# A head's value product in two stretches instead of four, in a fused transformer block

**Trace summary.** One profiled execution on the slowest core, in us unless ns is written; L12 is line 12 of the kernel. 1 busy time (PEld: TensorE's weight loads), 2 busy tenths in 40 slices (PEclk: granted clock), 3 DMA queues, 4 the chain that ended last, 5 costly groups with the idle time before them and its releaser, 6 DMA issues. The chain is left out here.

```text
span 1014.5 us, 19524 instructions
## 1 busy us (share of the span) xinstructions
PE 926.2 (91%) x6790; PEld 736.9 (73%) x6790; DVE 598.0 (59%) x1509; ACT 446.3 (44%) x1014; POOL 324.2 (32%) x647
## 2 busy tenths in 40 slices
PE   5576899999999999999999999999697999999998
PEld 2455677777776776776776776667486888888887
DVE  2746466666666666566666666663867555555555
ACT  2222455455554554554554554544441332333232
POOL 2020454454454553553553563222410110111010
PEclk9677799999999999999999999999888999999999
DMA  8000000000000000000000000002001001010002
GB/s 237 1 0 1 1 1 2 2 2 1 2 2 1 2 1 2 1 1 2 1 1 2 1 2 2 1 1 76 0 1 63 1 1 63 0 62 0 0 0 83
DMA packets 16324, 15.80 MB, mean 16 GB/s; under 512 B 5488, under 2 KB 12912, under 8 KB 16240
## 3 DMA queue, kind: packets, MB, share of 16 engines
q1 hardware_dynamic: 16240, 14.69, 4.7%
HBM read 12.59 MB, written 2.10 MB: 14 GB/s over the span
## 5 line engine op out<-in xcount | busy, mean ns | idle before, releaser
L661 ACT ACTIVATE prob<-sc 128x512 f32<-128x512 f32 (+3 forms) x384 | 185.3, 492 | 157.9 <-PE sc L553 152.7
L530 PE MATMUL mxp<-kst,qa 112*128 112x512 f32 (+2 forms) x384 | 149.7, 393 | 21.4 <-DVE pmax L773 15.0
L770 DVE CUSTOM_DVE_ANT_0 mxp<-mxp,mask_qk 128x128 f32<-128x128 f32 (+3 forms) x256 | 125.8, 491 | 72.0 <-PE mxp L531 72.0
L552 PE MATMUL sc<-qa,kst 114*128 114x512 f32 (+2 forms) x384 | 151.5, 395 | 4.1 <-ACT prob L661 0.6
L773 DVE TENSOR_REDUCE pmax<-mxp 128x1 f32<-128x512 f32 x128 | 88.5, 691 | 97.1 <-PE mxp L531 97.1
L553 PE MATMUL sc<-qb,kst 112*128 112x512 f32 (+2 forms) x384 | 134.6, 351 | 0.0
L707 POOL TENSOR_TENSOR qa<-qa,nothing 48x512 fp32r<-48x512 f32 x64 | 66.2, 1035 | 210.0 <-ACT qa L647 210.0
L531 PE MATMUL mxp<-kst,qb 112*128 112x512 f32 (+2 forms) x384 | 133.2, 353 | 0.0
L530 PEld LDWEIGHTS mxp<-kst,qa 112*128 112x128 f32 x384 | 73.9, 192 | 64.2 <-issue 51.5
L565 PE MATMUL acc<-prob,vst 128*32 128x128 f32 x2304 | 111.5, 279 | 5.6 <-ACT prob L661 5.1
L1171 DVE TENSOR_TENSOR hm<-sg,pc 128x512 f32<-128x512 f32 x64 | 43.8, 687 | 117.6 <-ACT sg L1093 117.6
(11 more groups left out here) (181 smaller groups left out, 1710.7 us busy)
## 6 DMA issues: line engine op xcount, KB each, us to landing
gu<-in_guT SPq DMA_DIRECT2D x8, 512.0 KB, 4.9
xT<-in_xT SPq DMA_DIRECT2D x4, 512.0 KB, 8.1
xin<-in_x SPq DMA_DIRECT2D x4, 512.0 KB, 11.0
dn<-in_dnT SPq DMA_DIRECT2D x8, 256.0 KB, 5.1
out_h<-h SPq DMA_DIRECT2D x4, 512.0 KB, 2.9
wkr<-in_W_krope SPq DMA_DIRECT2D x1, 512.0 KB, 5.0
wqx<-in_W_qrope SPq DMA_DIRECT2D x1, 256.0 KB, 5.3
wo<-in_W_o SPq DMA_DIRECT2D x1, 256.0 KB, 2.8
```

What stands on the lines that cost most here:

```text
L530: pe.matmul(out[:, 0:full], qa[0:ROWS, r, q], keys, start=True, stop=False)
L552: pe.matmul(out[:, left:W], kst[:, r, key], qa[:, r, q], start=True, stop=False)
L661: act.activation(prob[:, u, lo:W], sc[u % 2][:, lo:W], ACT.Exp, scale=SCALE).then_inc(exp_done, 1)
L770: dve.tensor_tensor_reduce(out=mxp[x % 2][:, 0:w], in0=mxp[x % 2][:, 0:w], in1=mask_qk[:, W - w:W], scale=1.0, scalar=LOWEST, op0=ALU.add, ...
```

**Timings so far.**

| | before |
|---|---|
| time, median of 3 | 1013.65 us |
| profiled execution, its own time | 1016.34 us |
| its span | 1014.5 us |
| TensorE (PE) busy | 926.2 us (91%) |
| VectorE (DVE) busy | 598.0 us (59%) |
| ScalarE (ACT) busy | 446.3 us (44%) |
| GpSimd (POOL) busy | 324.2 us (32%) |
| L565, the value products | 111.5 us busy, 2304 instructions, idle before them 5.6 us |
| granted TensorE clock, mean | 0.958 |

**Task.**

```python
q = jnp.concatenate([q_content, q_rope], axis=-1)
k = jnp.concatenate([k_content, k_rope], axis=-1)
scale = 1.0 / jnp.sqrt(jnp.float32(q.shape[-1]))
scores = jnp.einsum('bhqd,bhkd->bhqk', q, k) * scale
scores = jnp.where(causal[None, None], scores, jnp.float32(-jnp.inf))
attn = jax.nn.softmax(scores, axis=-1)
out = jnp.einsum('bhqk,bhkd->bhqd', attn, v)
```

**Patch.** The 12 steps of the value product are cut at step 7 alone (steps 0 to 6, 7 to 11) instead of at 3, 5 and 9. The first stretch now stands behind score step 8, and the other behind the turning of the maxima, where the last one stood. The stretches that stood behind steps 3, 6 and 11 go.

```diff
-VALUES = ((0, 3), (3, 5), (5, 9), (9, NS))
+VALUES = ((0, 7), (7, NS))
 NV = len(VALUES)
...
-    order = """S2 S3 V0 X0 S4 T1 X1 L1 X2 S5 P0 X3 S6 V1 S7 X4 X5 P1 S8 X6 X7 S9 X8 X9
-               P2 S10 X10 X11 S11 V2 U0 M0 V3 K0 N0 N1 O0"""
+    order = """S2 S3 X0 S4 T1 X1 L1 X2 S5 P0 X3 S6 S7 X4 X5 P1 S8 V0 X6 X7 S9 X8 X9
+               P2 S10 X10 X11 S11 U0 M0 V1 K0 N0 N1 O0"""
```

**After the run.** The edit cost 1.7% of the run time.

The changed kernel takes 1030.88 us (median of 4 runs, 1028.56 to 1033.46) where the kernel before takes 1013.76 us (median of 4, 1009.97 to 1016.22). The ratio is 1.0173, with a 95% interval of 1.0133 to 1.0213: slower by about 17 us. The profiled execution took 1028.56 us itself, its span is 1026.8 us, and its mean granted clock 0.963 (0.958 before).

A forecast was written before the change was run, and what follows sets the result against it. The prediction took TensorE to be the limit in the attention stage, almost without idle time. Its terms summed to about +0.3 us a head, times 32 about +10 us, giving 1023 us, 8 times in 10 between 1010 and 1034.

The forecast's parts named there:

- arrive about 1 us early: Ahead of the turning of the maxima: without the stretch of 32, TensorE waits for VectorE's last maximum operation; nothing gained there.
- The last stretch grows by two steps behind the wait: After the turning of the maxima: three steps become five, 2 x 0.23 = 0.46 us a head, less 0.1 us.
- 0.1 us of slack: End of a head: 0.1 us taken off the 0.46 us by which the longer last stretch lengthens it.
- A stretch has an overhead: Value product on TensorE: each stretch costs about 0.16 us, plus an estimated 0.1 us of filling at its neighbours.
- 0.1 to 0.2 us gained: Middle of a head: one stretch and a 0.18 us wait less, two steps more; 0.1 to 0.2 us gained.
- Heads without projections: Score pairs and maxima come closer: 0.2 to 0.3 us waiting for copied operands, under 0.1 us averaged over heads.
- The rival: Maxima run ahead, wait stays small, two overheads of 0.3 us leave 32 heads: 995 to 1005 us; faster by over 0.5%: 0.13.

**Why the prediction was right in direction and range, and 8 us low.**

The prediction was 1023 us, between 1010 and 1034, slower by over 0.5% with a chance of 0.68. Measured were 1030.88 us against 1013.76: the direction and the range hold, the likeliest value was 8 us too low.

**The main cause.** Half of the heads also carry three projections of the next group, a quarter two and a quarter none. Between a head's last chunk of maxima and the turning of the maxima, TensorE has to wait for VectorE's last maximum operation. The way from that chunk to the turning is called the gap here. Before, a stretch of 32 value products (4 of the 12 steps, 1.08 us) filled this gap. The change takes them out and puts two of their steps behind the wait and two ahead of the gap, where each lengthens the head. The gap stays about as long (2.63 us before, 2.61 after in half of the heads; 2.36 and 2.24 in the others), now with 0.85 to 1.31 us of waiting in it, where TensorE was forecast to arrive about 1 us early; between 140 and 640 us of the trace these waits grew from 2.3 to 29.0 us. With two of the steps put back into the gap as a stretch of their own the kernel took 1017.44 us instead of 1030.88, and with all four put back (the cuts at 5 and 9, so that only the first two stretches are merged) 1004.17 us. The four steps outside the gap thus cost 26.7 us; merging the first two stretches alone gains 9.3 us against the kernel before (1013.42 us beside these runs), and the rest, about 17 us, is what the change cost. The changed kernel with its first stretch moved into the gap, and the cut in two left alone, took 992.07 us. So it is the place that costs, not the number of stretches.

**The last stretch grows by two steps behind the wait.** Forecast were 2 x 0.23 = 0.46 us a head, less 0.1 us of slack. From the turning of the maxima to the turning of the output it went from 2.69 to 3.13 us, +0.44, and back to 2.69 with two steps put back into the gap. The slack existed only in the heads with two projections or none, where the gap came out 0.12 us shorter; where TensorE waited 0.18 us before, there was none, and it came out 0.02 us shorter. So the mean is 0.07 us instead of 0.1, and this part of the sum, 0.36 us forecast, measured 0.37.

**A stretch has an overhead.** Forecast were 0.16 us in it and 0.1 us at its neighbours. With only the first two of the four stretches merged (five steps, in the place ahead of maxima chunk 6; 1004.17 us) the way from chunk 4 to 6 grew by 1.32 us in heads with three projections and that from 6 to 11 by 0.10, 1.42 us together; with seven steps, as in the changed kernel, by 1.76 + 0.10 = 1.86. Two steps are therefore 0.44 us, 0.22 each, and 0.32 us of the 1.42 are overhead. The two short stretches taken away had cost 1.84 us with a wait of 0.17 in it; less 5 x 0.22 that leaves about 0.3 us each. So the overhead was sized about right. The Trainium skill (TensorEngine Tiling (Array Packing), "Key Properties") says that changing the tiling mode drains TensorE. In the trace the value products use 32 columns of the array (`128*32`) and the scores and maxima 128 (`112*128` or `114*128`), and the timeline fits such a drain: the first product of 512 columns behind a stretch is shown with 0.50 us and its partner starts 0.34 us later (422.27 and 422.61 in the changed kernel), otherwise mostly 0.23 to 0.31. The busy time of the value products, 111.5 us with four stretches, 103.3 and 103.4 in the two kernels with three and 97.2 and 96.9 in the two with two, falls by 6 to 8 us with each 32 stretches that go. No run here separates the drain from other starting costs.

**The step that was off: "0.1 to 0.2 us gained" in the middle.** In heads with projections the middle gained nothing: from the turning of the output to chunk 11 a head with three projections took 14.09 us before and 14.12 after. The terms of the prediction say so themselves: one overhead of 0.26 us and one wait of 0.18 us go, together 0.44, and two steps of 0.23 us come, together 0.46. The runs show the two sides: with only the first two stretches merged, without the two steps more, that way took 13.68 us, 0.40 less than before, and the two steps then added 0.43. So the gain was a slip of the sum. Against 0.15 us, the middle of what was forecast, it is 0.18 us a head, about 6 us over 32 heads and the larger part of the 8 us that were missing.

**Heads without projections.** Forecast were 0.2 to 0.3 us of waiting for the copied operands, under 0.1 us on average. Measured was 0.50 us more from the turning of the output to chunk 11 (12.11 to 12.61), 0.13 us over all heads, which accounts for about 2 us more of the 8. A wait of 0.29 us stands ahead of chunk 4; by the starts, 0.68 us lie between the product before it (399.35) and chunk 4, where 0.23 is usual. The timeline of the changed kernel shows what was late:

```profile
398.62 0.69 DVE L762 TENSOR_TENSOR qb<-prep,qa 48x512 fp32r<-48x512 f32 x1
398.71 1.03 POOL L707 TENSOR_TENSOR qa<-qa,nothing 48x512 fp32r<-48x512 f32 x1 [2.26 <-ACT qa L647]
399.22 0.55 DVE L770 CUSTOM_DVE_ANT_0 mxp<-mxp,mask_qk 128x384 f32<-128x384 f32 x1
399.79 0.08 DVE L770 DVE_READ_ACCUMULATOR2_ANT pmax<- 128x1 f32 x1
400.03 0.47 PE L530 MATMUL mxp<-kst,qa 112*128 112x512 f32 x1 [0.29 <-DVE pmax L770]
```

L762 and L707 are copies of the operands, L770 a chunk of maxima, L530 the product of chunk 4. GpSimd's part of the copying (L707) ends at 399.74, so TensorE would have waited for it too, but VectorE's chunk of maxima (L770, to 399.87) ended last. It stood behind VectorE's own part of the copying (L762, to 399.31) in that engine's order. The place was right and the copying is behind the wait, though partly by way of a chunk of maxima; the size forecast was about half. The same loss shows with only the first two of the four stretches merged: these heads didn't gain (17.17 to 17.24 us), where the others gained 0.40.

**The rival** (VectorE's maxima run ahead as the first half tightens, so that the wait stays small, 995 to 1005 us) didn't come about. VectorE doesn't run ahead: the seven-step stretch stands right ahead of chunk 6, VectorE waits 3.07 us for that chunk in heads with projections, and from chunk 6 to 11 such a head takes 4.19 us where it took 4.09 (3.72 and 3.62 with two projections). A time of that size is reached only where the gap is filled: 1004.17 us with the stretch of 32 left in it, 992.07 with the stretch of 44 in it.

**What to carry to other kernels.**

In this kernel TensorE is about 90% busy and still has a wait in each head that doesn't get shorter when the work in it is taken out. Work cost nothing inside that wait and its full length anywhere else on TensorE. So before stretches are merged to save their overhead (0.3 us each here), find the wait that each of them fills, and merge them into that place: the same two stretches gave 1030.88 us with the gap empty and 992.07 us with the gap filled. The busy time of the group that was changed fell in both (111.5 us before, 97.2 and 96.9 after) and says nothing about which it will be.

**What the runs showed of the hardware.**

The wait ahead of the turning of the maxima was 1.31 us in heads with a third projection and 0.85 us in the others. Most of the difference is that two tiny operations of VectorE (128x8) took 0.43 and 0.30 us where they otherwise take 0.17: together 0.39 us, and from chunk 11 to the turning of the maxima these heads take 2.61 us instead of 2.24. In the timeline of the changed kernel the two run beside GpSimd's work on that projection:

```profile
427.58 0.87 POOL L481 TENSOR_TENSOR ros<-raw,sin 128x128 f32<-128x128 f32 x2
...
428.04 0.43 DVE L778 TENSOR_TENSOR mx<-pmax 128x8 f32<-128x8 f32 x1
428.50 0.17 DVE L780 TENSOR_SCALAR mq<-mx 128x8 fp32r<-128x8 f32 x1
428.53 0.46 POOL L484 TENSOR_TENSOR qk<-roc,ros 128x128 f32<-128x128 f32 x1
428.71 0.30 DVE L782 SCALAR_TENSOR_TENSOR mq<-mx,mq 128x8 fp32r<-128x8 f32 x1
```

L778 ends at 428.47, just as GpSimd's L481 does at 428.45, and L782 at 429.01, as GpSimd's L484 does at 428.99. The kernel before shows the same (0.44 and 0.30 us, in the head with a third projection). The Trainium skill (SBUF — State Buffer, "SBUF: two separate sides") says that VectorE and GpSimd share a pair of ports which one instruction holds to its end, and that on VectorE's side an operation with two inputs in SBUF takes part in this when GpSimd's reads SBUF. The trace agrees as far as these two go: both have two inputs, both start while GpSimd's operation runs, and they take 0.26 and 0.13 us longer and end with it. L780, with a single input, keeps its 0.17 us, but it starts 0.03 us ahead of L484 (428.50 and 428.53), so it doesn't show that a single input is spared. And in the heads with two projections or none L778 starts in the last 0.08 us of a GpSimd operation of another kind (L715, which zeroes the later keys) and still takes 0.17 us. No run took GpSimd's work away, so that it is what lengthens the two operations is argued from the times and not shown.
